# Single-head attention: multiplying its weight pairs on chip and working in place

**Profiler page.** The page is one execution under the profiler, slowest core; times in us unless marked ns, Lnnn a source line. Parts: engine busy times, 40 slices in busy tenths (PEclk is TensorE's granted clock), DMA queues, the critical chain, the costliest instruction groups (busy, mean ns, idle before and its releaser), DMA issues. The chain is left out here.

```text
span 2174.0 us, 41092 instructions
## 1 busy us (share of the span) xinstructions
PE 1972.1 (91%) x15672; PEld 1718.0 (79%) x15672; DVE 1282.9 (59%) x2587; ACT 1089.0 (50%) x2929; POOL 527.5 (24%) x354
## 2 busy tenths in 40 slices
PE   6999996989999999999899999999979896888975
PEld 4677675988999999998699999999969784565653
DVE  6888885245545555545555555555523384888883
ACT  3787876554434333444444433344355432466653
POOL 3555543545000000000420000000025323324230
PEclk9999998999999999999999999999989997899986
DMA  5000002100000000013000000000120000000000
GB/s 185 2 2 1 2 2 90 66 5 1 6 6 5 5 0 5 5 34 117 16 6 6 5 0 5 5 5 5 42 70 1 15 25 1 1 10 6 6 11 10
DMA packets 31709, 42.81 MB, mean 20 GB/s; under 512 B 2050, under 2 KB 23652, under 8 KB 31332
## 3 DMA queue, kind: packets, MB, share of 16 engines
q1 hardware_dynamic: 31588, 41.16, 5.7%
HBM read 32.76 MB, written 2.10 MB: 16 GB/s over the span
## 5 line engine op out<-in xcount | busy, mean ns | idle before, releaser
L761 DVE TENSOR_TENSOR w_head_lo<-banks,w_head_hi 128x512 fp32r<-128x512 f32 x128 | 88.1, 691 | 249.4 <-ACT w_head_hi L673 241.8
L692 ACT ACTIVATE arena<-banks 128x512 f32<-128x512 f32 x128 | 74.8, 596 | 295.5 <-PE banks L551 291.3
L727 DVE TENSOR_TENSOR arena<-banks,cols 128x512 f32<-128x512 f32 x128 | 88.6, 692 | 227.3 <-PE banks L118 227.1
L470 POOL TENSOR_TENSOR w_hT_lo<-arena,w_hT_hi 128x512 fp32r<-128x512 f32 x16 | 20.9, 1307 | 821.1 <-ACT w_hT_hi L647 821.1
L685 ACT ACTIVATE arena<-banks,arena 128x129 f32<-128x129 f32 x512 | 181.2, 377 | 39.6 <-DVE arena L741 39.5
L964 POOL TENSOR_TENSOR arena<-arena 128x1024 f32<-128x1024 f32 x64 | 150.5, 2376 | 162.1 <-DVE arena L1250 162.1
L673 ACT ACTIVATE w_head_hi<-banks 128x512 fp32r<-128x512 f32 x128 | 76.4, 597 | 196.2 <-PE banks L561 196.1
L1168 ACT ACTIVATE arena<-arena 128x128 f32<-128x128 f32 x512 | 162.5, 393 | 1.8 <-DVE arena L1259 1.7
L116 PE MATMUL banks<-w_wo_lo,w_head_hi 128*128 128x256 f32 x512 | 148.6, 290 | 1.3 <-DVE w_head_lo L761 1.3
L116 PE MATMUL banks<-w_hT_lo,w_hi 128*128 128x256 f32 x512 | 146.6, 286 | 0.0
L116 PE MATMUL banks<-w_kv_lo,w_hi 128*128 128x256 f32 x512 | 145.2, 284 | 0.2
(11 more groups left out here) (310 smaller groups left out, 5820.5 us busy)
## 6 DMA issues: line engine op xcount, KB each, us to landing
arena<-ctx_t SPq DMA_DIRECT2D x24, 256.0 KB, 2.5
arena<-in_L_xattn_wq SPq DMA_DIRECT2D x8, 512.0 KB, 4.9
arena<-in_L_xattn_wk SPq DMA_DIRECT2D x8, 512.0 KB, 6.0
arena<-in_L_xattn_wv SPq DMA_DIRECT2D x8, 512.0 KB, 7.1
arena<-in_L_xattn_wo SPq DMA_DIRECT2D x8, 512.0 KB, 9.5
x<-in_x SPq DMA_DIRECT2D x4, 512.0 KB, 6.5
ctx_t<-in_ctx_t SPq DMA_DIRECT2D x1, 2048.0 KB, 11.7
arena<-in_L_xattn_w SPq DMA_DIRECT2D x2, 1024.0 KB, 12.8
```

The lines of the kernel that those rows point to most:

```text
L692: act.activation(probT[:, b, :, :], bank[5 + b][:, :].rearrange("p (h q) -> p h q", h=HG), ACT.Copy).then_inc(probT_ok, 1)
L727: dve.tensor_tensor(qT[:, h:h + 2, :], bank[use % 2][:, :].rearrange("p (h t) -> p h t", h=2), core.col(bias, g * HG + h, 2)[:, :, None].t ...
L761: dve.tensor_tensor(head_lo[:, two, :], bank[5 + half][:, :].rearrange("p (h t) -> p h t", h=2), head_hi[:, two, :], ALU.subtract).then_in ...
```

**Timings so far.**

| what | value |
|---|---|
| time, median of 3 runs | 2176.59 us (2173.49 to 2176.7) |
| the profiled execution: time, and its span in the trace | 2175.74 us, 2174.0 us |
| mean granted TensorE clock of that execution | 0.958 of full speed |
| TensorE matmuls (PE) busy | 1972.1 us, 91% |
| VectorE (DVE) busy | 1282.9 us, 59% |
| ScalarE (ACT) busy | 1089.0 us, 50% |
| GpSimd (POOL) busy | 527.5 us, 24% |
| first instruction of `l2`, a rounding of w_q on ScalarE (L1716) | 1713.29 us after the span's start |
| last transpose of rows in `l2` (L1602) | 1781.7 us after the span's start |

**Reference program.**

```python
def _L2_xattn_ref(h_english, h_lojban, w_q, w_k, w_v, w_o, alpha):
    h = h_english.shape[-1]
    q = jnp.einsum('blh,oh->blo', h_english, w_q)
    k = jnp.einsum('bsh,oh->bso', h_lojban, w_k)
    v = jnp.einsum('bsh,oh->bso', h_lojban, w_v)
    scores = jnp.einsum('blh,bsh->bls', q, k) / jnp.sqrt(jnp.float32(h))
    probs = jax.nn.softmax(scores, axis=-1)
    context = jnp.einsum('bls,bsh->blh', probs, v)
    delta = jnp.einsum('blh,oh->blo', context, w_o)
    return h_english + alpha * delta
```

**Change tried.** The weights are multiplied with each other at the stage's start: `QK` is w_q transposed times w_k, and `VO` is w_v transposed times w_o transposed, each as four plain fp32 matmuls of 256 columns, and each is then split into a rounded part and a rest. Rows are projected by `QK`, and scores are taken of that with the context itself, so no k is made. The context is projected by `VO`, so that probabilities times that value are already the update; the output projection and the copy `headT` are gone. The update is scaled by alpha and added to `core.x` in one VectorE instruction, and the statistics are taken from `core.x` in place. The context is read where it lies instead of being copied by a DMA per pair, and the rows are transposed from `core.x` without a copy. The rounded context and the values have two buffers each. The rest of the rows is computed on VectorE from PSUM, and no longer on GpSimd. The loop is unrolled. The kernel's arguments w_q, w_k and w_v are passed as they are, no longer transposed.

```diff
         @block.gpsimd
         def _(gp):
...
+            for p in range(NP):
+                gp.wait_ge(cx_hi_ok, p + 1)
+                wait(gp, v_ready, p - 1)
+                gp.tensor_tensor(cx_lo[:, parity(p), :, :], context(p), cx_hi[:, parity(p), :, :], ALU.subtract).then_inc(cx_ok, 1)
         @block.tensor
         def _(pe):
+            def fold(to, left, right):
+                for t in range(KC):
+                    for k in range(KC):
+                        mm = pe.matmul(to[:, t * D:(t + 1) * D], left[:, k, t * P:(t + 1) * P], right[:, k, :], start=(k == 0), stop=(k == KC - 1))
+                mm.then_inc(fold_ready, 1)
...
-            def project_qk(p):
-                pe.wait_ge(xT_ok, p + 1)
-                wait(pe, q_ok, p)
-                project(p, bank[1], wq, xT_r, q_ready)
-                wait(pe, k_ok, p)
-                pe.wait_ge(kv_ok, p + 1)
-                project(p, bank[2], wk, kv_r, k_ready)
+            def project_q(p):
+                pe.wait_ge(xT_ok, p + 1)
+                wait(pe, q_ok, p)
+                for t in range(KC):
+                    for k in range(KC):
+                        mm = split_product(pe, Q[:, t * PT:(t + 1) * PT], [w[:, k, t * P:(t + 1) * P] for w in (qk_hi, qk_lo)],
+                                           [x[:, k, :] for x in (xT_hi, xT_lo)], k == 0, k == KC - 1)
+                mm.then_inc(q_ready, 1)
...
             def scores(p):
                 pe.wait_ge(q_ok, p + 1)
-                pe.wait_ge(k_ok, p + 1)
                 wait(pe, exp_ok, p)
                 for b in range(PAIR):
                     for k in range(KC):
-                        mm = pe.matmul(bank[4][:, b * P:(b + 1) * P], qT[:, k, b * P:(b + 1) * P], kT[:, k, b * P:(b + 1) * P],
+                        mm = pe.matmul(S[:, b * P:(b + 1) * P], qT[:, k, b * P:(b + 1) * P], context(p)[:, k, b * P:(b + 1) * P],
                                        start=(k == 0), stop=(k == KC - 1))
...
             def weigh_values(p):
                 pe.wait_ge(probT_ok, p + 1)
                 pe.wait_ge(v_ok, p + 1)
-                wait(pe, headT_ok, p)
-                for k in range(KC):
-                    for b in range(PAIR):
-                        mm = pe.matmul(bank[6][:, k * PT + b * P:k * PT + (b + 1) * P], v[:, b, k * P:(k + 1) * P], probT[:, b, :], start=True, stop=True)
-                mm.then_inc(pv_ok, 1)
-
-            def project_out(p):
-                pe.wait_ge(headT_ok, p + 1)
-                wait(pe, scaled_ok, p)
+                wait(pe, added, p)
                 for b in range(PAIR):
-                    for k in range(KC):
-                        mm = pe.matmul(bank[7][:, b * D:(b + 1) * D], headT[:, k, b * P:(b + 1) * P], wo[:, k, :], start=(k == 0), stop=(k == KC - 1))
-                mm.then_inc(out_ok, 1)
+                    mm = pe.matmul(OUT[:, b * D:(b + 1) * D], probT[:, b, :], v[:, parity(p), b, :], start=True, stop=True)
+                mm.then_inc(out_ready, 1)
...
+            x_transpose(0)
+            core.wait_loaded(pe, stage, "w_q", "w_k")
+            fold(QK, wq, wk)
+            core.wait_loaded(pe, stage, "w_v", "w_o")
+            fold(VO, wv, wo)
+            pe.wait_ge(fold_ok, 1)
+            project_q(0)
+            x_transpose(1)
+            pe.wait_ge(fold_ok, 2)
+            project_v(0)
+            for p in range(NP):
+                scores(p)
+                if p > 0:
+                    weigh_values(p - 1)
+                if p + 1 < NP:
+                    project_q(p + 1)
+                if p + 2 < NP:
+                    x_transpose(p + 2)
+                if p + 1 < NP:
+                    project_v(p + 1)
                 prob_transpose(p)
+            weigh_values(NP - 1)
         @block.scalar
         def _(act):
...
+            context_hi(0)
+            rows_hi(0)
+            fold_hi(0, qk_hi, QK)
+            fold_hi(1, vo_hi, VO)
+            context_hi(1)
+            rows_hi(1)
+            copy_v(0)
+            for p in range(NP):
+                exps(p)
+                if p + 2 < NP:
+                    rows_hi(p + 2)
+                if p + 1 < NP:
                     copy_v(p + 1)
+                if p + 2 < NP:
+                    context_hi(p + 2)
+                copy_probs(p)
...
         @block.vector
         def _(dve):
+            def rows_lo(p):
+                dve.wait_ge(xT_hi_ok, p + 1)
+                dve.tensor_tensor(xT_lo[:, :, :], halves(XT), xT_hi[:, :, :], ALU.subtract).then_inc(xT_ok, 1)
...
+            def residual(p):
+                dve.wait_ge(out_ready, p + 1)
+                dve.scalar_tensor_tensor(core.x[:, pair_of(p), :], halves(OUT), alpha[:, 0:1], core.x[:, pair_of(p), :],
+                                         ALU.mult, ALU.add).then_inc(added, 1)
+
+            def statistics(p):
+                dve.wait_ge(added, p + 1)
+                for b in range(PAIR):
+                    dve.bn_stats(core.stats[:, b, :], core.x[:, p * PAIR + b, :]).then_inc(stat, 1)
+                dve.wait_ge(stat, p * PAIR + PAIR)
+                for b in range(PAIR):
+                    dve.bn_aggr(core.mv[:, p * PAIR + b, :], core.stats[:, b, :])
...
+            rows_lo(0)
+            fold_lo(0, qk_lo, QK, qk_hi)
+            fold_lo(1, vo_lo, VO, vo_hi)
+            copy_q(0)
+            rows_lo(1)
             core.wait_loaded(dve, stage, "alpha")
+            for p in range(NP):
+                row_max(p)
+                if p > 0:
+                    residual(p - 1)
+                if p + 1 < NP:
+                    copy_q(p + 1)
+                scale_probs(p)
+                if p > 0:
+                    statistics(p - 1)
+                if p + 2 < NP:
+                    rows_lo(p + 2)
+            residual(NP - 1)
+            statistics(NP - 1)
```

More of the change, by code:

```diff
@@ L1530, in single_attention @@
     SCALE = float(D) ** -0.5
-    pre = "L2_xattn_"
     with ExitStack() as ctx:
@@ L1534, in single_attention @@
         sem = Signals(core, ctx, f"s_")
[L1535 to L1546, removed]
+        wq, wk, wv, wo, alpha = (core.weight(stage, w) for w in ("w_q", "w_k", "w_v", "w_o", "alpha"))
+        (qk_hi, qk_lo), (vo_hi, vo_lo), (xT_hi, xT_lo) = (
+            [sb.rounded(f"s_{t}_{part}", [P, KC, n]) for part in ("hi", "lo")] for t, n in (("qk", D), ("vo", D), ("xT", PT)))
@@ L1547, in single_attention @@
+        cx_hi, cx_lo = (sb.rounded(f"s_cx_{part}", [P, 2, KC, PT]) for part in ("hi", "lo"))
+        qT = sb("qT", [P, KC, PT])
+        v = sb("v", [P, 2, PAIR, D])
+        prob = sb("prob", [P, PAIR, P])
+        probT = sb("probT", [P, PAIR, P])
         top, shift, total, inv = (sb(t, [P, PAIR]) for t in ("top", "shift", "total", "inv"))
         bank = core.bank
-        xi_ok, xt_ok, xT_ok, kv_ok = sem("xi_ok"), sem("xt_ok"), sem("xT_ok"), sem("kv_ok")
-        q_ready, k_ready, v_ready = sem("q_ready"), sem("k_ready"), sem("v_ready")
@@ L1551, in single_attention @@
[L1551 to L1555, removed]
@@ L1556, in single_attention @@
-        kv_in_ok, kv_hi_ok = sem("kv_in_ok"), sem("kv_hi_ok")
+        XT, Q, V, S, T, OUT, QK, VO = bank
+        fold_ready, fold_hi_ok, fold_ok = sem("fold_ready"), sem("fold_hi_ok"), sem("fold_ok")
+        xt_ready, xT_hi_ok, xT_ok = sem("xt_ready"), sem("xT_hi_ok"), sem("xT_ok")
+        cx_hi_ok, cx_ok = sem("cx_hi_ok"), sem("cx_ok")
+        q_ready, q_ok, v_ready, v_ok = sem("q_ready"), sem("q_ok"), sem("v_ready"), sem("v_ok")
+        score_ok, top_ok, shift_ok, exp_ok, inv_ok, prob_ok = (sem(t) for t in ("score_ok", "top_ok", "shift_ok", "exp_ok", "inv_ok", "prob_ok"))
@@ L1557, in single_attention @@
+        pt_ready, probT_ok, out_ready, added, stat = (sem(t) for t in ("pt_ready", "probT_ok", "out_ready", "added", "stat"))
         block = ctx.enter_context(nc.Block())
-        def within(p, ahead):
-            return not isinstance(p, int) or p + ahead < NP
-        halves = lambda t, n: t[:, :].rearrange("p (k t) -> p k t", k=n)
+        parity = lambda p: p % 2
+        pair_of = lambda p: slice(p * PAIR, (p + 1) * PAIR)
+        context = lambda p: core.cT[:, :, p * PT:(p + 1) * PT]
+        halves = lambda t: t[:, :].rearrange("p (k t) -> p k t", k=KC)
@@ L1565, in _ @@
         @block.sync
         def _(sp):
-            def body(p):
-                wait(sp, v_ready, p)
-                sp.dma_start(kv_in[:, :, :], core.cT[:, :, bass.ts(p, PT)]).then_inc(kv_in_ok, DMA)
             core.load(sp, stage)
-            over_pairs(sp, body)
         @block.gpsimd
         def _(gp):
[L1576 to L1593, removed]
+            for p in range(NP):
+                gp.wait_ge(cx_hi_ok, p + 1)
+                wait(gp, v_ready, p - 1)
+                gp.tensor_tensor(cx_lo[:, parity(p), :, :], context(p), cx_hi[:, parity(p), :, :], ALU.subtract).then_inc(cx_ok, 1)
@@ L1595, in _ @@
         @block.tensor
         def _(pe):
+            def fold(to, left, right):
```

(144 more changed lines are left out.)

**Forecast.** The prediction took TensorE to bound each pair of the stage. It summed 18 us over seven pairs, minus 1 at the start, plus 4 at the end, to 21 us off 2176.6: 2156 us, range 2150 to 2164.

**Outcome.** Faster: a run takes 1.7% less time than it did.

The changed kernel takes 2137.35 us (median of 4 runs, 2136.82 to 2138.01) against 2176.64 us for the kernel before in the same session: a ratio of 0.9825, 95% interval 0.9813 to 0.9837, or 39.3 us less. The forecast was 20.6 us less, so the direction was right and the gain is nearly twice as large. The profiled execution's span is 2136.3 us, against 2174.0 us.

What follows compares the result with a forecast made beforehand.

Steps and rivals of the forecast that it cites:

- TensorE sets the pace, 9.45 of 10 us busy: Middle of the stage: matmuls are under way in 9.45 of 10 us at full clock, so TensorE bounds a pair.
- 66 instructions, 73 in a window of 10 us, so a pair takes 9.0 us: Pair before the change: 66 TensorE instructions by the code, against 73 in a 10 us window, give about 9.0 us.
- 3.6 us of TensorE's work go: Per pair: k projection (1.4 us) and output projection (2.2 us) go, probabilities times v stays equal; 9.0 becomes 5.4 us.
- 0.9 to 1.1 us of the gain go into new waits: Per pair: ScalarE's copy of v and context rounding, and VectorE's q copy, delay TensorE; 5.4 becomes 6.3 to 6.5 us.
- Seven equal pairs, 18 us: Intervals between pairs: each of seven gets 2.6 us shorter, 18 us in all.
- The two weight products lose 1 us at the start: Stage start: 16 instructions, some 7 us, fall partly into TensorE's gap; first k projection goes; 1 us lost.
- 4 us at the end: Last pair: headT copy, output projection and separate scaling (3.6 us) leave its chain, with the new rows' copies; 4 us gained.
- The clock falls and the kernel takes 2187 us: Whole stage: TensorE waits so often that its clock falls, a pair takes some 10.8 us, kernel about 2187; slower: 0.03.

**Why the prediction was right in direction and wrong in size.**

**The main cause of the measured 39.3 us.** The time from one pair's scores to the next's fell from 9.50 to 5.91 us, and the seven such intervals gave 30.2 of the 37.6 us by which the stage got shorter. In the kernel before, three things of nearly the same length held a pair: a loop through VectorE's row update, 9.50 us; TensorE's own turn, 9.0 to 9.2 us with its short waits; and a loop through the copies of v and of the rows, GpSimd's rest (the part of the rows that rounding leaves) and the q projection, 9.0 us as measured once the other two were eased. The change shortens all three, and a pair falls to 5.91 us, where TensorE sets the pace. None of them is worth much by itself. With most of the k and the output projection left out of the kernel before, a pair stayed at 9.50 us and the kernel took 0.9975 of its time. With the row update in place alone (and VectorE's loop unrolled for it) a pair took 9.17 us (ratio 0.9994), with both 9.01 us (0.9943), and with the rows also transposed where they lie, and earlier, 8.10 us (0.9912). The whole change is at 0.9825. The other way round, with TensorE's removed work put back into the changed kernel, a pair took 9.07 us and the kernel 2160.5 us: 23 us for work of which the greater part, cut by itself from the kernel before, was worth 5 to 7 us.

**Where the forecast lost its time.** It had 21 us for the stage, and 37.6 us came off. Of the 16.6 us between, 6.0 lie in the first pair, 6.1 in the next six, 2.9 at the start and 1.6 at the end.

**"TensorE sets the pace, 9.45 of 10 us busy": wrong.** TensorE's work filled all but 0.54 us of the loop of 9.50 us, so it looked like the limit. The tell was on VectorE. In the window that gave the 9.45 us, VectorE itself was busy for 8.57 us (7.7 us in the two windows after it). And it took each pair's maximum (L1746) right behind its row update (L304 is the last step of that), without idle time, although the scores had ended 0.9 us earlier, at 1766.3 us. Timeline of the kernel before (start and duration in us):

```profile
1766.42 0.87 DVE L304 TENSOR_SCALAR mean_var<-mean_var_new 128x4 f32 x1 [0.15 <-DVE mean_var_new L302]
...
1767.20 0.41 DVE L1746 TENSOR_REDUCE arena<-banks 128x2 f32<-128x256 f32 x1
```

The Trainium skill, "Perfetto Trace Analysis", section "Identifying the Most-Contended Engine", says to optimize the engine with the highest occupancy first, and to judge TensorE by the arithmetic that it does or by its weight loads rather than by its busy matmuls. By busy matmuls and by weight loads (8.80 of 10 us) that is TensorE here, and the run with its work cut alone doesn't agree: nothing came off the pair.

**"66 instructions, 73 in a window of 10 us, so a pair takes 9.0 us": mis-sized.** From scores to scores a pair took 9.50 us. A window that is no whole number of pairs holds more or fewer of the dense stretches. That is 0.5 us a pair.

**"3.6 us of TensorE's work go": some 0.4 us too high, and the total right by luck.** 9.50 - 5.91 = 3.59 us is what the period lost, but the work put back into the changed kernel took only 9.07 - 5.91 = 3.16 us; the rest is the 0.4 us by which the old loop was longer than that. The output projection was priced at 2.2 us, from a mean that takes in the last pair's 3.57 us at about half the clock; in the middle its 8 instructions took 1.84 us.

**"0.9 to 1.1 us of the gain go into new waits": wrong.** One wait is left, 0.37 us ahead of probabilities times values, for ScalarE's copy of the probabilities, which stands behind the copy of v and the next context as the forecast said. The two old waits, 0.54 us, went away. VectorE didn't take over, as forecast, though it is busy for 4.9 us a pair (8.32 of 10 us) and not 4.3.

**"Seven equal pairs, 18 us": the first one was missed.** The seven intervals gave 30.2 us, 8.6 of them in the first. In the kernel before, TensorE waited 1.85 us there for the rows' rest and was granted only 0.57 of its clock just after, that is 1.2 GHz for most of that stretch. Windows of the kernel before (from and to, length, the busy us and instructions of TensorE's matmuls, its weight loads, VectorE, ScalarE and GpSimd, then granted clock, DMA share, GB/s):

```profile
1724.10:1728.00 3.90, 2.05 (x18) 1.86 (x17) 0.59 (x2) 2.27 (x5) 1.38 (x2) 1.00 0.22 71
1728.00:1732.00 4.00, 3.79 (x21) 3.52 (x20) 1.32 (x4) 1.92 (x5) 1.16 (x1) 0.57 0.00 0
```

Split matmuls started 0.21 us apart from 1728.0 to 1731.4 us. After the change there is no idle time in that interval, and the weighing of values, 1.5 us with its wait, has moved behind the next scores, so this interval doesn't hold it at all: 4.41 us. The old first pair was 3.5 us longer than one in the middle, and the new one is 1.5 us shorter.

**"The two weight products lose 1 us at the start": wrong sign.** The start became 1.9 us shorter. The products took 5.0 us and not 7, most of it in time in which TensorE waited before. The clock is full when they end: the first projections start 0.12 us apart. With transposes put in the products' place they started 0.21 us apart, and the first scores came only 0.5 us earlier.

**"4 us at the end": right in kind, too small.** It was 5.6 us. The last output projection of the kernel before, priced at 2.2 us, took 3.57 us, at a granted clock of 0.55 after waits of 2.22, 0.47 and 0.78 us.

**"The clock falls and the kernel takes 2187 us": did not happen.** TensorE is busy for 9.26 of 10 us at the full clock in the middle of the changed stage. The clock rather helped at the start: from 1712 to 1722 us 0.83 of it was granted, against 0.66 before.

The runs add up to the cause of the pairs' 30 us, but not piece by piece. Of the 2.2 us from 8.10 to 5.91 us, 1.23 are waits of TensorE (1.60 us before, 0.37 us after), and by an estimate from the same timelines 0.65 are the remains of the two projections that the run at 8.10 us still held. Which edit took which wait away (values weighed one pair later, two buffers, the context read in place, the update straight from the probabilities) was not taken apart further, and unrolling was not tried by itself.

**What to carry to other kernels.**

An engine that is busy for 95% of a repeating stretch may fill a loop that it doesn't set: before pricing a cut on it, follow one turn of each loop through the other engines, and count which of them come out within a few per cent of the period. Where several do, cutting one gives next to nothing, as it did here, and the gain of a change that cuts all of them is the distance to the next limit, so price it by the new schedule's period and not by a sum of parts. Measure the period between two starts of the same instruction, and price the first and last turns by themselves.

**What the runs showed of the hardware that was not expected.**

A small VectorE instruction can take the time of a GpSimd one that runs beside it. In the changed kernel the scaling of 128x2 maxima (L1719) takes 0.17 us in the first and the last pair, but 0.92 us in the middle, where it ends as GpSimd's does. Timeline of the changed kernel:

```profile
1733.44 1.27 POOL L1567 TENSOR_TENSOR s_cx_lo<-ctx_t,s_cx_hi 128x512 fp32r<-128x512 f32 x1 [4.64 <-ACT s_cx_hi L1658]
1733.82 0.92 DVE L1719 TENSOR_SCALAR arena<-arena 128x2 f32<-128x2 f32 x1
```

1733.44 + 1.27 = 1734.71 us, and 1733.82 + 0.92 = 1734.74 us. In the kernel before, the copies of the new rows and of their mean and variance show the same: 0.43 and 0.17 us alone, up to 1.32 and 0.99 us beside GpSimd. There they lay in the loop of 9.50 us; at 1.32 and 0.87 us, as in most middle pairs, the two together are 1.6 us longer than alone. So part of what eased that loop is that the new update needs neither copy. The Trainium skill, "SBUF — State Buffer", section "Who interferes with whom", says that VectorE and GpSimd share one pair of ports as an exclusive lock: a VectorE instruction in one of its two-port modes, which `tensor_scalar` can enter, and a GpSimd one block each other, and whichever issues first holds the pair for its whole instruction. The trace agrees: the instructions that grew are of that kind, while a `tensor_reduce` (L1717) beside the same GpSimd instruction took 0.42 us, as it does alone.

Also not expected: of the five microseconds of added weight products, 2.3 came back from the clock. It was at 0.72 on average while they ran (1712 to 1718 us) and full behind them, so that the projections and the transpose between them took 3.5 us; with short transposes in the products' place they ran at a granted clock of 0.50 (1713 to 1718 us) and took 5.8 us.
